# Normalising a plane earlier: two instructions moved in a 25-step factorisation on eight cores

## The chip, the cores and the metric

The program runs on the 8 cores of one Trainium2 chip, one image of the batch on each; the cores do not talk to each other. The metric is the device time of the slowest core in microseconds (us). A core has five engines with a queue of instructions each: TensorE (PE; the loading of its weights is shown as PEld), VectorE (DVE), ScalarE (ACT), GpSimd (POOL) and SyncE (SP), which here only issues DMAs. An engine runs its instructions in the order in which they are written, and semaphores make one engine wait for another.

## The reference

The input is (8, 96, 56, 56). It is layer-normalised over the channels and made non-negative, then 25 steps of a non-negative factorisation run over it, with a grouped 3x3 convolution (4 groups of 24 channels) and its transpose:

```
def body(i, h):
    recon = conv_transpose2d(h, w, padding, groups)
    ratio = x / (recon + EPS)
    h = h * conv2d(ratio, w, padding, groups)
    h = h / (h.sum(axis=1, keepdims=True) + EPS)
    return h
```

The result is added to the input, and a layer norm and a two-layer network with GELU follow. Nearly all of the time goes into the 25 steps.

## The kernel before

**Layout.** A core holds one image. The 96 channels are 4 groups of 24, the 56 rows 4 phases of 14 slots; a *plane* is one group, with 4 x 32 partitions for phase and channel. The rows are cut into two *strips*: A is slots 0 to 6, B slots 7 to 13 (14 with the halo). So there are 8 planes, A0 to A3 and B0 to B3, each 128 partitions by 7 x 56 = 392 elements (448 where the halo counts). Each has a bank of PSUM of its own.

**One iteration.** PE forms the reconstruction (the transposed convolution, L428) from `h` cut into two half-precision parts, a rounded *high* part and the *low* rest, each also in a copy shifted by 64 partitions (`h_odd`). Per plane there are 12 products with the high part and 6 with the low part, in pairs on the two halves of PE's columns. ACT makes a first guess of the reciprocal by Ln and Exp (L662, L668), POOL multiplies it with `x` (L364), DVE refines it and writes the ratio (L901, L907); the ratio, too, is copied shifted by 64 partitions (`r_odd`; for strip B by ACT, L677 and L678). PE convolves it (L469). DVE multiplies it into `h` (`product`, L915). Then the channels are summed: POOL adds three planes (L372, L375), PE sums over partitions with a matrix of -1 (L478 for strip A, in the middle of the convolution of B1; L485 and L489 for strip B, at the start of the next iteration), ACT makes Ln and Exp of it (`sum_seed`, L607 and L610), DVE turns this into the inverse (`channel_inverse`, L928 and L929) and normalises each plane (`normalise`, L932).

**From a normalised plane back to PE.** ACT rounds it into `h_even` (`high_part`, L688). DVE copies the rounded plane shifted into `h_odd` by two copies (`shift_down` L938, `shift_up` L942); for A0 and A3 ACT does this itself from `h` (L694, L698). POOL subtracts the rounded plane for the low part (`low_part`, L380), and SP shifts that by two DMAs (L309, L310), A1 and A2 together, every other plane by itself.

**The order around the change.** All of it is written out by hand, per engine. PE takes, after the sum over strip B: the high parts of A0 and A1, the low part of A0, the high parts of A2 and A3, the low parts of A1, A2, A3, then for each plane of B its high and low part; then the convolutions B0, A0 to A3, B1 to B3. POOL takes the low parts in the order A0 to A3, B0 to B3. On DVE the stretch between the last product of strip B (`product(it, B, 3)`) and the inverse of strip B is where the change lies; on ACT it is the start of an iteration, around `sum_seed(it - 1, B)`. The Ln and Exp wait for PE's sum over strip B (`chan_done`), the rounding for DVE's normalising (`h_ready`).

Of the kernel before, what the change touches and what calls it, by code (L numbers as in the profile page):

```python
# [36 lines left out]
A, B = range(STRIPS)  # L37
# [8 lines left out]
def nth(it, g):  # L46

    return it * GROUPS + g + 1


def build_nnmf_block(nc, x_shifted, x_phases, w_taps, ln_params, w1, b1, w2, b2, out):
# [17 lines left out]
    with ExitStack() as ctx:  # L69
# [63 lines left out]
        def conv_bank(s, g):  # L133
            return bank(GROUPS * s + g, h_size(s))
# [4 lines left out]
        def channel_bank(s):  # L139
            return bank(GROUPS * s + GROUPS - 2, h_size(s))  # L140
# [19 lines left out]
        def h_slots(s):  # L160
            return slice(H_CUT[s], H_CUT[s + 1])
# [4 lines left out]
        def h_size(s):  # L166
            return H_CUT[s + 1] - H_CUT[s]
# [4 lines left out]
        def h_plane(s, g):  # L172
            return h[:, g, h_slots(s), :]
# [426 lines left out]
        def _(act):  # L600
# [5 lines left out]
            def log_exp(src, dst, eps, factor, power, signal):  # L606
                act.activation(dst, src, ACT.Ln, bias=guard[:, eps:eps + 1], scale=factor).then_inc(log_done, 1)  # L607
                logs[0] += 1
                act.wait_ge(log_done, logs[0])
                act.activation(dst, dst, ACT.Exp, scale=power).then_inc(signal, 1)  # L610
# [48 lines left out]
            def recon_log(it, s, g):  # L659
                act.wait_ge(recon_done[s], nth(it, g))  # L660
                eps = G_R if it > 0 else G_R_FIRST
                act.activation(seed_plane(seed, g, s), recon_bank(s, g), ACT.Ln, bias=guard[:, eps:eps + 1],  # L662
                               scale=-1.0).then_inc(recon_logged[s], 1)

            def recon_exp(it, s, g):
                dst = seed_plane(seed, g, s)
                act.wait_ge(recon_logged[s], nth(it, g))
                act.activation(dst, dst, ACT.Exp, scale=-1.0).then_inc(seed_ready[s], 1)  # L668

            def recon_seed(it, s, g):  # L670
                recon_log(it, s, g)
                recon_exp(it, s, g)

            def copy_ratio(it, g):
                a, e = R_CUT[B], R_CUT[B + 1]
                act.wait_ge(ratio_ready[B], nth(it, g))
                act.activation(r_odd[0:64, g, h_slots(B), 1:1 + W], r_even[64:128, g, h_slots(B), 1:1 + W], ACT.Copy)  # L677
                act.activation(r_odd[64:128, g, a - 1:e - 1, 1:1 + W], r_even[0:64, g, a:e, 1:1 + W], ACT.Copy)\  # L678
                    .then_inc(r_by_act, 1)

            def sum_seed(it, s):
                act.wait_ge(chan_done[s], it + 1)
                first = R_CUT[s]
                log_exp(channel_bank(s), norm[:, first:first + h_size(s), :], G_H, -1.0, -1.0, norm_seed_ready)

            def high_part(it, s, g):
                act.wait_ge(h_ready[s], nth(it, g))
                act.activation(h_even[:, g, 0, h_slots(s), 2:2 + W], h_plane(s, g), ACT.Copy)\  # L688
                    .then_inc(hi_ready[s], 1)

            def shift_down(it, g):
                a, e = H_CUT[A], H_CUT[A + 1]
                act.wait_ge(h_ready[A], nth(it, g))
                act.activation(h_odd[64:128, g, 0, a:e, 2:2 + W], h[0:64, g, a:e, :], ACT.Copy)  # L694

            def shift_up(it, g):
                a, e = H_CUT[A], H_CUT[A + 1]
                act.activation(h_odd[0:64, g, 0, a + 1:e + 1, 2:2 + W], h[64:128, g, a:e, :], ACT.Copy)\  # L698
                    .then_inc(hi_by_act, 1)

            for it in range(N_ITER):
                if it > 0:
                    sum_seed(it - 1, B)
                    high_part(it - 1, A, 3)
                    shift_down(it - 1, 3)
                    shift_up(it - 1, 3)
                    high_part(it - 1, B, 0)
                    recon_log(it, A, 0)
                    high_part(it - 1, B, 1)
                    high_part(it - 1, B, 2)  # L710
                    high_part(it - 1, B, 3)
                    recon_exp(it, A, 0)
                    recon_seed(it, A, 1)
                    recon_log(it, A, 2)
                    recon_seed(it, B, 0)
                    recon_exp(it, A, 2)
                else:
                    recon_seed(it, A, 0)
                    recon_seed(it, B, 0)
                    recon_seed(it, A, 1)  # L720
                    recon_seed(it, A, 2)
                recon_seed(it, B, 1)
                copy_ratio(it, 0)
                recon_seed(it, A, 3)
                recon_seed(it, B, 2)
                copy_ratio(it, 1)
                recon_seed(it, B, 3)
                copy_ratio(it, 2)
                copy_ratio(it, 3)
                sum_seed(it, A)  # L730
                if it < LAST:
                    shift_down(it, 0)
                    high_part(it, A, 0)
                    shift_up(it, 0)
                    high_part(it, A, 1)
                    high_part(it, A, 2)
# [31 lines left out]
        def _(dve):  # L768
# [141 lines left out]
            def product(it, s, g):  # L910
                dve.wait_ge(conv_done[s], nth(it, g))
                if it == 0:
                    dve.tensor_scalar(h_plane(s, g), conv_bank(s, g), h_fill, None, ALU.mult).then_inc(u_ready[s], 1)
                else:
                    dve.tensor_tensor(h_plane(s, g), h_plane(s, g), conv_bank(s, g), ALU.mult)\  # L915
                        .then_inc(u_ready[s], 1)
# [14 lines left out]
            def normalise(it, s, g):  # L931
                dve.scalar_tensor_tensor(h_plane(s, g), h_plane(s, g), H_SCALE, channel_bank(s),  # L932
                                         ALU.mult, ALU.mult).then_inc(h_ready[s], 1)
# [11 lines left out]
            def shift_high(it, s, g):  # L945
                shift_down(it, s, g)
                shift_up(it, s, g)
# [6 lines left out]
            for it in range(N_ITER):  # L954
                newton(it, A, 0)
                if it > 0:
                    newton(it, A, 1)
                    shift_high(it - 1, B, 3)
                ratio(it, A, 0)
                newton(it, B, 0)  # L960
                ratio(it, B, 0)
                if it == 0:
                    conv_weights()
                    newton(it, A, 1)
                ratio(it, A, 1)
                newton(it, B, 1)
                if it == 0:
                    ratio(it, B, 1)
                    normalise_x(A, 2)
                    normalise_x(B, 2)  # L970
                    newton(it, A, 2)
                else:
                    newton(it, A, 2)
                    ratio(it, B, 1)
                ratio(it, A, 2)
                if it == 0:
                    normalise_x(A, 3)
                    normalise_x(B, 3)
                newton(it, A, 3)
                ratio(it, A, 3)  # L980
                newton(it, B, 2)
                ratio(it, B, 2)
                product(it, B, 0)
                product(it, A, 0)
                newton(it, B, 3)
                ratio(it, B, 3)
                for g in range(1, GROUPS):
                    product(it, A, g)
                total(it)
                if it == LAST:  # L990
                    channel_inverse(it, A)
                else:
                    product(it, B, 1)
                    channel_inverse(it, A)
                    normalise(it, A, 0)
                    product(it, B, 2)
                    normalise(it, A, 1)
                    normalise(it, A, 2)
                    product(it, B, 3)
                    shift_high(it, A, 1)  # L1000
                    normalise(it, A, 3)
                    shift_high(it, A, 2)
                    channel_inverse(it, B)
                    normalise(it, B, 0)
                    normalise(it, B, 1)
                    normalise(it, B, 2)
                    shift_high(it, B, 0)
                    normalise(it, B, 3)
                    shift_high(it, B, 1)
                    shift_high(it, B, 2)  # L1010
# [69 lines left out]
```

## Time and profile before

| | |
|---|---|
| Time, median of 3 runs | 915.53 us (912.54 to 917.45) |
| The profiled execution | 916.28 us |
| Its span on the slowest core (core 0) | 914.5 us (cores: 904.4 to 914.5) |
| PE busy | 863.6 us, 94% of the span |
| DVE busy | 684.2 us, 75% |
| ACT busy | 565.0 us, 62% |
| POOL busy | 486.9 us, 53% |
| Mean granted clock of TensorE, core 0 | 0.985 of full |

The span goes from the first to the last instruction of a core; the time has some 1.8 us more around it. PE's busy time is that of pipelined products and does not tell by itself how near PE is to its limit; whether it stood still is seen from the waits. An engine with a busy share of 50 to 75% can still be the last to finish something for which PE waits. Each of the 24 repetitions with a successor lasts about 32 us, and the stretch that the change touches lies around 360 us in the iteration that the rows below show.

### The profile page before, as it was taken

The numbers are of one execution on the slowest core, as the hardware profiler recorded it, in microseconds if no ns is written. First come the engines' busy times: TensorE is split into PE (matmuls) and PEld (weight loads), VectorE is DVE, ScalarE is ACT, GpSimd is POOL, SyncE is SP. The second block draws the span as 40 slices with busy tenths as digits, with TensorE's granted clock in tenths as the row PEclk, the third lists the DMA queues.
The fourth block names the chain that finished last, engine by engine and source line by source line (L and its number), as shares of the span: only waits on it lengthen the run. The fifth ranks groups of instructions, "written<-read, shape, count | busy, mean of one in ns | idle before, by whom it ended". The sixth has DMA issues, their size and how long they took to land.

```text
span 914.5 us, 17058 instructions; the slowest of 8 cores (904.4 to 914.5 us)
## 1 busy us (share of the span) xinstructions
PE 863.6 (94%) x6536; PEld 422.3 (46%) x6536; DVE 684.2 (75%) x1328; ACT 565.0 (62%) x1064; POOL 486.9 (53%) x512
## 2 busy tenths in 40 slices
PE   7879999999999999999999999999999999999688
PEld 3425445544544544454454455445445444544234
DVE  5868778877977887797687778779778777877631
ACT  2737567666756765675585677567568566756252
POOL 2137556655755655675575566557557556655000
PEclk9989999999999999999999999999999999999799
DMA  4032113212211321221131122122113112212142
GB/s 114 6 100 65 39 43 74 48 42 57 65 41 42 73 47 43 57 62 38 47 73 38 40 69 52 39 56 64 38 45 73 43 38 66 55 40 51 70 152 77
DMA packets 57857, 52.11 MB, mean 57 GB/s; under 512 B 15440, under 2 KB 57520, under 8 KB 57648
## 3 DMA queue, kind: packets, MB, share of 16 engines
q1 hardware_dynamic: 51552, 48.31, 21.5%
q10 hardware_dynamic: 6224, 2.71, 1.2%
q8 instruction: 51, 0.84, 0.4%
q14 instruction: 30, 0.25, 0.1%
HBM read 6.63 MB, written 4.42 MB: 12 GB/s over the span
## 4 chain that ended last, share of the span: by engine, by line
PE 65%; DMA 11%; DVE 8%; POOL 7%; ACT 5%; issue 2%; SPq 2%; DVEq 0%; POOLq 0%
PE ps L469 35%; PE ps L428 21%; DMA h_odd<-h_even 8%; POOL h_even L380 4%; PE ps L414 3%; PE ps L478 2%; DVE h L932 2%; DVE h L915 2%; POOL usum L375 1%; POOL xseed L364 1%; DVE ps L929 1%; SPq L309 1%; DVE ps L928 1%; PE ps L590 1%; DMA xn<-in_x_shifted_dram 1%
## 5 line engine op out<-in xcount | busy, mean ns | idle before, releaser
L469 PE MATMUL ps<-r_even,wt_c 128*64 128x392 f32 x1200 | 407.8, 495 | 6.1 <-ACT r_odd L678 3.7
L469 PE MATMUL ps<-r_odd,wt_c 128*64 128x392 f32 x1200 | 408.0, 495 | 0.0
L428 PE MATMUL ps<-h_odd,wt_t 128*64 128x392 f16 (+1 forms) x1728 | 323.0, 345 | 16.2 <-DMA h_odd<-h_even 16.1
L428 PE MATMUL ps<-h_even,wt_t 128*64 128x392 f16 (+1 forms) x1728 | 323.0, 345 | 0.0
L364 POOL TENSOR_TENSOR xseed<-xn,seed 128x392 f32<-128x392 f32 (+1 forms) x200 | 214.7, 1090 | 107.9 <-ACT seed L668 97.4
L469 PEld LDWEIGHTS ps<-r_even,wt_c 128*64 128x64 f32 x1200 | 163.0, 137 | 207.3 <-issue 190.7
L428 PEld LDWEIGHTS ps<-h_odd,wt_t 128*64 128x64 f16 x1728 | 185.1, 109 | 147.3 <-DMA h_odd<-h_even 29.9
L380 POOL TENSOR_TENSOR h_even<-h,h_even 128x392 f16<-128x392 f32 x192 | 167.7, 889 | 62.2 <-ACT h_even L688 61.6
L915 DVE TENSOR_TENSOR h<-h,ps 128x392 f32<-128x392 f32 x192 | 105.3, 559 | 110.7 <-PE ps L469 110.1
L428 PEld LDWEIGHTS ps<-h_even,wt_t 128*64 128x64 f16 x1728 | 185.4, 109 | 1.0
L469 PEld LDWEIGHTS ps<-r_odd,wt_c 128*64 128x64 f32 x1200 | 163.3, 137 | 20.8 <-issue 20.8
L907 DVE SCALAR_TENSOR_TENSOR r_even<-ps,xseed 128x392 f32<-128x392 f32 x200 | 117.0, 595 | 37.5 <-POOL xseed L364 33.9
L607 ACT ACTIVATE norm<-ps,guard 128x392 f32<-128x392 f32 (+1 forms) x56 | 33.0, 589 | 152.4 <-PE ps L478 126.7
L372 POOL TENSOR_TENSOR usum<-h 128x392 f32<-128x392 f32 x50 | 50.9, 1017 | 140.7 <-DVE h L915 133.6
L688 ACT ACTIVATE h_even<-h 128x392 f16<-128x392 f32 x192 | 95.9, 524 | 44.6 <-DVE h L932 43.7
L662 ACT ACTIVATE seed<-ps,guard 128x392 f32<-128x392 f32 (+1 forms) x200 | 119.0, 600 | 5.6 <-PE ps L428 2.7
L901 DVE SCALAR_TENSOR_TENSOR ps<-ps,seed 128x392 f32<-128x392 f32 x200 | 114.7, 595 | 2.2 <-ACT seed L668 1.4
L668 ACT ACTIVATE seed<-seed 128x392 f32<-128x392 f32 (+1 forms) x200 | 107.7, 550 | 4.8
L932 DVE SCALAR_TENSOR_TENSOR h<-h,ps 128x392 f32<-128x392 f32 x200 | 105.3, 558 | 3.2
L942 DVE COPY h_odd<-h_even 64x392 f16<-64x392 f16 x144 | 80.5, 559 | 1.9
L375 POOL TENSOR_TENSOR usum<-usum,h 128x392 f32<-128x392 f32 x50 | 50.8, 1017 | 53.5 <-DVE h L915 49.8
L677 ACT ACTIVATE r_odd<-r_even 64x392 f32<-64x392 f32 x100 | 53.0, 530 | 38.5 <-DVE r_even L907 37.2
(80 smaller groups left out, 582.0 us busy)
## 6 DMA issues: line engine op xcount, KB each, us to landing
h_odd<-h_even SPq DMA_DIRECT2D x288, 52.5 KB, 2.0
r_odd<-r_even SPq DMA_DIRECT2D x100, 101.5 KB, 2.1
r_odd<-r_even SPq DMA_DIRECT2D x100, 87.0 KB, 2.2
h_odd<-h_even SPq DMA_DIRECT2D x48, 105.0 KB, 2.3
x_res<-in_x_phases_dram SPq DMA_DIRECT2D x1, 1568.0 KB, 7.1
y_scratch<-h SPq DMA_DIRECT2D x2, 784.0 KB, 7.7
n_scratch<-xn SPq DMA_DIRECT2D x2, 784.0 KB, 5.2
m_n<-n_scratch SPq DMA_DIRECT2D x8, 147.0 KB
```

The lines of the kernel that those rows point to most:

```text
L364: pool.tensor_tensor(seed_plane(xseed, g, s), xn_plane(s, g), seed_plane(seed, g, s), ALU.mult)\
L380: pool.tensor_tensor(low, h_plane(s, g), high, ALU.subtract).then_inc(lo_ready[s], 1)
L428: last = pe.matmul(dst[tile:tile + 64], wt_t[:, w_part, g, kx, :, :] .rearrange("p a b -> p (a b)"), src[:, g, h_part, a:e, col:col + W], ...
L469: last = pe.matmul(dst[tile:tile + 64], wt_c[:, g, kx, :, :].rearrange("p a b -> p (a b)"), src[:, g, a:e, kx:kx + W], start=kx == 0, stop ...
L662: act.activation(seed_plane(seed, g, s), recon_bank(s, g), ACT.Ln, bias=guard[:, eps:eps + 1], scale=-1.0).then_inc(recon_logged[s], 1)
L668: act.activation(dst, dst, ACT.Exp, scale=-1.0).then_inc(seed_ready[s], 1)
L688: act.activation(h_even[:, g, 0, h_slots(s), 2:2 + W], h_plane(s, g), ACT.Copy)\
L901: dve.scalar_tensor_tensor(prod, prod, -eps, seed_plane(seed, g, s), ALU.add, ALU.mult)\
L907: dve.scalar_tensor_tensor(r_even[:, g, r_slots(s), 1:1 + W], recon_bank(s, g), 2.0, seed_plane(xseed, g, s), ALU.add, ALU.mult).then_inc( ...
L915: dve.tensor_tensor(h_plane(s, g), h_plane(s, g), conv_bank(s, g), ALU.mult)\
L932: dve.scalar_tensor_tensor(h_plane(s, g), h_plane(s, g), H_SCALE, channel_bank(s), ALU.mult, ALU.mult).then_inc(h_ready[s], 1)
L942: dve.tensor_copy(h_odd[0:64, g, 0, a + 1:e + 1, 2:2 + W], h_even[64:128, g, 0, a:e, 2:2 + W])\
```

## The change

Two calls change their places, one on ACT and one on DVE. Instructions, operands and semaphores are the same; a plane's rounding on ACT still waits for its normalising on DVE.

```
@@ (ACT)
             for it in range(N_ITER):
                 if it > 0:
+                    high_part(it - 1, A, 3)
                     sum_seed(it - 1, B)
-                    high_part(it - 1, A, 3)
                     shift_down(it - 1, 3)
                     shift_up(it - 1, 3)
                     high_part(it - 1, B, 0)
@@ (DVE)
                     normalise(it, A, 1)
                     normalise(it, A, 2)
                     product(it, B, 3)
+                    normalise(it, A, 3)
                     shift_high(it, A, 1)
-                    normalise(it, A, 3)
                     shift_high(it, A, 2)
                     channel_inverse(it, B)
                     normalise(it, B, 0)
```

On DVE, from the last product of strip B to the inverse of strip B, the kernel before has (L915 `product`, L938 and L942 the two copies of `shift_high`, L932 `normalise`, L928 and L929 the inverse):

```order
L915 TENSOR_TENSOR h<-h,ps 128x392 [waits conv_done_b]
L938 COPY h_odd<-h_even 64x7x56 [waits hi_ready_a]
L942 COPY h_odd<-h_even 64x7x56
L932 SCALAR_TENSOR_TENSOR h<-h,ps 128x392
L938 COPY h_odd<-h_even 64x7x56 [waits hi_ready_a]
L942 COPY h_odd<-h_even 64x7x56
L928 SCALAR_TENSOR_TENSOR ps<-ps,norm 128x392 [waits norm_seed_ready]
```

The normalising of A3 stood between the copies of A1 and those of A2. The changed kernel has at the same place:

```order
L915 TENSOR_TENSOR h<-h,ps 128x392 [waits conv_done_b]
L932 SCALAR_TENSOR_TENSOR h<-h,ps 128x392
L938 COPY h_odd<-h_even 64x7x56 [waits hi_ready_a]
L942 COPY h_odd<-h_even 64x7x56
L938 COPY h_odd<-h_even 64x7x56 [waits hi_ready_a]
L942 COPY h_odd<-h_even 64x7x56
L928 SCALAR_TENSOR_TENSOR ps<-ps,norm 128x392 [waits norm_seed_ready]
```

The normalising now stands ahead of all four copies, which follow each other without anything between them.

On ACT, at the turn from one iteration to the next, the kernel before has (L688 the rounding `high_part`, L607 and L610 the Ln and Exp of strip B's sum, L694 and L698 the shifted copies of A3):

```order
L688 ACTIVATE h_even<-h 128x7x56 [waits h_ready_a] x2
L607 ACTIVATE norm<-ps,guard 128x392 [waits chan_done_b]
L610 ACTIVATE norm<-norm 128x392 [waits log_done]
L688 ACTIVATE h_even<-h 128x7x56 [waits h_ready_a]
L694 ACTIVATE h_odd<-h 64x7x56 [waits h_ready_a]
L698 ACTIVATE h_odd<-h 64x7x56
L688 ACTIVATE h_even<-h 128x7x56 [waits h_ready_b]
```

A1 and A2 were rounded ahead of the Ln, A3 behind the Exp. The changed kernel has:

```order
L688 ACTIVATE h_even<-h 128x7x56 [waits h_ready_a] x3
L607 ACTIVATE norm<-ps,guard 128x392 [waits chan_done_b]
L610 ACTIVATE norm<-norm 128x392 [waits log_done]
L694 ACTIVATE h_odd<-h 64x7x56 [waits h_ready_a]
L698 ACTIVATE h_odd<-h 64x7x56
L688 ACTIVATE h_even<-h 128x7x56 [waits h_ready_b]
```

A3 is rounded together with A1 and A2, and only its shifted copies stay behind the Exp. On PE, POOL and SP the order is the same as before.

## Rows read from the trace of the kernel before

**Rows 1.** The page: its head, and busy time of each engine.
```profile
span 914.5 us, 17058 instructions; the slowest of 8 cores (904.4 to 914.5 us)
...
PE 863.6 (94%) x6536; PEld 422.3 (46%) x6536; DVE 684.2 (75%) x1328; ACT 565.0 (62%) x1064; POOL 486.9 (53%) x512
```

**Rows 2.** Waits of PE: line, waited for, us in total, times, longest us.
```profile
PE ps L428 <- DMA h_odd<-h_even: 16.1, 22, 1.3
```

**Rows 3.** Chain of waits, first and last sum over strip A: start us, us, what.
```profile
66.13 0.88 PE ps L478 x4
...
841.75 0.90 PE ps L478 x4
```

**Rows 4.** Chain of waits, 258 to 291 us.
```profile
258.34 0.88 PE ps L478 x4
...
265.39 13.29 PE ps L428 x144
...
290.04 0.88 PE ps L478 x4
```

**Rows 5.** Chain of waits, 419 to 453 us.
```profile
419.20 0.88 PE ps L478 x4
...
452.27 0.87 PE ps L478 x3
```

**Rows 6.** Timeline of ACT around 278 us: start us, us, instructions, idle before.
```profile
277.88 0.58 ACT L678 ACTIVATE r_odd<-r_even 64x448 f32<-64x448 f32 x1
```

**Rows 7.** Timeline of PE around 278 us.
```profile
278.52 0.54 PE L469 MATMUL ps<-r_even,wt_c 128*64 128x392 f32 x1
```

**Rows 8.** Timeline of DVE, 360 to 364 us.
```profile
360.28 0.56 DVE L915 TENSOR_TENSOR h<-h,ps 128x392 f32<-128x392 f32 x1 [0.23 <-PE ps L469]
360.88 0.29 DVE L938 COPY h_odd<-h_even 64x392 f16<-64x392 f16 x1
361.19 0.83 DVE L942 COPY h_odd<-h_even 64x392 f16<-64x392 f16 x1
362.04 0.56 DVE L932 SCALAR_TENSOR_TENSOR h<-h,ps 128x392 f32<-128x392 f32 x1
362.64 0.27 DVE L938 COPY h_odd<-h_even 64x392 f16<-64x392 f16 x1
362.92 0.27 DVE L942 COPY h_odd<-h_even 64x392 f16<-64x392 f16 x1
363.22 0.57 DVE L928 SCALAR_TENSOR_TENSOR ps<-ps,norm 128x392 f32<-128x392 f32 x1
```

**Rows 9.** Timeline of POOL, 361 to 365 us (low parts A1 to A3).
```profile
361.00 1.72 POOL L380 TENSOR_TENSOR h_even<-h,h_even 128x392 f16<-128x392 f32 x2
...
363.50 0.88 POOL L380 TENSOR_TENSOR h_even<-h,h_even 128x392 f16<-128x392 f32 x1 [0.77 <-ACT h_even L688]
```

**Rows 10.** Timeline of ACT, 360 to 369 us.
```profile
360.32 0.95 ACT L688 ACTIVATE h_even<-h 128x392 f16<-128x392 f32 x2
361.85 0.59 ACT L607 ACTIVATE norm<-ps,guard 128x392 f32<-128x392 f32 x1 [0.58 <-PE ps L489]
362.47 0.53 ACT L610 ACTIVATE norm<-norm 128x392 f32<-128x392 f32 x1
...
365.04 0.53 ACT L688 ACTIVATE h_even<-h 128x392 f16<-128x392 f32 x1 [0.52 <-DVE h L932]
...
368.17 0.53 ACT L688 ACTIVATE h_even<-h 128x392 f16<-128x392 f32 x1 [1.29 <-DVE h L932]
```

**Rows 11.** Timeline of PE, 362 to 368 us.
```profile
362.65 0.34 PE L428 MATMUL ps<-h_odd,wt_t 128*64 128x392 f16 x1
...
367.12 0.36 PE L428 MATMUL ps<-h_odd,wt_t 128*64 128x392 f16 x1 [0.73 <-DMA h_odd<-h_even]
```

**Rows 12.** DMA queues, 364.6 to 366.0 us: packets, MB, share of 16 engines.
```profile
q8 instruction: 1, 0.02, 5.3%
```

**Rows 13.** Chain of waits, 653 to 662 us.
```profile
657.58 3.58 DMA h_odd<-h_even
```

More of the change, by code:

```diff
@@ L702, in _ @@
                 if it > 0:
+                    high_part(it - 1, A, 3)
                     sum_seed(it - 1, B)
-                    high_part(it - 1, A, 3)
                     shift_down(it - 1, 3)
@@ L999, in _ @@
                     product(it, B, 3)
+                    normalise(it, A, 3)
                     shift_high(it, A, 1)
-                    normalise(it, A, 3)
                     shift_high(it, A, 2)
```

## The prediction, made before the changed kernel ran

> **What bounds the kernel now.** I read the page first: TensorE (PE) is busy for 94% of a span of 914.5 us [rows 1], so the question is what ends PE's few waits. The list of waits comes second: in the loop PE waits for one thing of any size, the DMA that brings shifted low halves into `h_odd`, 16.1 us in 22 waits [rows 2]. That is under one wait in each of the 24 iterations with a successor, so the third view is the length of an iteration. L478 (the sum over strip A) runs once in each; the first and the last of 25 stand 841.75 - 66.13 = 775.62 us apart [rows 3], 32.32 us on average. The 24 distances are not equal: the shortest is 290.04 - 258.34 = 31.70 us, where PE goes through all 144 transposed products without a break [rows 4], the longest 452.27 - 419.20 = 33.07 us [rows 5]. So 31.70 us is the floor, and on average 0.62 us of waiting stands above it. In the iteration that I follow below, that wait is 0.73 us, ahead of the low part of A's second plane [rows 11], and beside the strip shifts one packet of instructions stood in the DMA queues just then [rows 12].
>
> The fourth reading is what holds the floor. In the shortest iteration ScalarE (ACT) ends the last copy of B's first ratio (L678) at 277.88 + 0.58 = 278.46 us [rows 6], and PE starts on the convolution that reads it at 278.52 us [rows 7]. There are 0.06 us between them. In an iteration at the floor, then, two chains end together: PE's own work, and the chain strip B's inverse, its normalising, rounding, the seeds, the ratio, that copy. Whatever delays the second delays the iteration as soon as it exceeds the wait that PE has anyway.
>
> **The change, part by part.** No instruction is added or removed, on any engine; two move. On VectorE (DVE) the product that normalises A's plane 3 goes ahead of the two copies for plane 1. On ACT the rounding of that plane goes ahead of the Ln and Exp of strip B's sum.
>
> *DVE.* Before: the last product of strip B ends at 360.84 us, two copies for plane 1 take 0.29 and 0.83 us, the normalising 0.56 us, two copies for plane 2 0.27 us each, and B's inverse starts at 363.22 us [rows 8]. The same kind of copy takes 0.27 or 0.83 us, and GpSimd (POOL) says when. POOL runs its low parts of A's planes 1 and 2 back to back from 361.00 to 362.72 us [rows 9], so about 361.00 to 361.88 and 361.84 to 362.72. The copy that began at 361.19 ended at 362.02, which is 0.14 us after the first of these; the two copies at 362.64 and 362.92, beside the end of the second and the gap behind it, ran at 0.27 us. A copy that meets a running POOL operation ends about 0.13 us after it.
>
> After: the normalising has no wait, so it follows the product at the pitch of such pairs, about 360.76 to 361.32 us. The first copy starts at about 361.35, inside POOL's plane 1, and ends at 361.88 + 0.13 = 362.01. The second starts at 362.03, inside POOL's plane 2, and ends at 362.72 + 0.13 = 362.85. Now comes the gap in which the last two copies used to run. POOL's fourth low part began at 363.50 us because it waited 0.77 us for ACT's rounding of plane 3 [rows 9]. That rounding now comes at about 361.35 to 361.88: ACT ends planes 1 and 2 at 361.27 [rows 10], and the plane is normalised at 361.32. So POOL has its operand in time and goes straight on, about 362.68 to 363.56 us, and the gap is gone. The third copy, from 362.87, ends at 363.56 + 0.13 = 363.69; the fourth, with POOL idle, at 363.98. B's inverse starts at about 364.01 us instead of 363.22: **0.79 us later**.
>
> The Trainium skill (SBUF — State Buffer, Who interferes with whom) has the pair of ports that VectorE and GpSimd share as an exclusive lock for a whole instruction, on whichever side starts first. The rows agree for the copies; by the rule POOL's fourth low part would also stand behind the second copy, some 0.13 us, the delay would be 0.92 us and the sum some 24 x 0.13 = 3.1 us larger. In rows 9 POOL's two operations take 1.72 us together with a copy let in at either end, 0.86 each, so I see no such price on POOL and stay at 0.79.
>
> Bounds of this delay: if POOL's fourth operation found no copy in its way, the third copy would cost 0.27 us and the delay would be 363.22 less 363.46, so 0.24 us; if all four copies cost 0.83 us it would be 361.35 + 4 x 0.85 = 364.75, so 1.5 us. I take 0.79, since each of its steps is one of the two rows 0.27 and 0.83.
>
> *ACT.* The Ln of B's sum started at 361.85 us and the Exp ended at 362.47 + 0.53 = 363.00 [rows 10]. The rounding ahead of it ends at about 361.88, so the Ln slips by 0.1 us at most; the seed is ready by 363.1, and DVE does not ask for it before 364.01. Cost nothing, covered by DVE being late by more.
>
> *What is behind DVE.* B's three normalisings wait for that inverse; ACT's rounding of B's plane 0 waited 0.52 us for DVE at 365.04 and that of plane 3 1.29 us at 368.17 [rows 10]. POOL's low parts of B wait for that ACT. All of them are led by DVE, so all move by 0.79 us, the ratio copy L678 with them, and the SP queue's shifts for B too. The SP queue otherwise gains: A's plane 3 is shifted some 0.35 us earlier, as it is now queued right behind planes 1 and 2.
>
> *PE.* Its high part of A's plane 1 stands at 362.65 us [rows 11] and needs the second copy, now 362.85 and a semaphore: a new wait of about 0.25 us. It lies in the same iteration as the 0.79 us and ahead of it, so it is part of that wait and not added to it.
>
> **The sum.** The floor of an iteration goes from 31.70 to 31.70 + 0.79 = 32.49 us. If every iteration came to just that, 24 x 32.49 = 779.76 us stand against 775.62: +4.1 us. But 7 of the 24 distances are above 32.49 already, by 1.9 us together, for the sake of a late DMA that the change does not remove. If they keep their length: 4.1 + 1.9 = **+6.0 us**. The other 17, with 0.0 to 0.7 us of wait above the floor, are filled up to 32.49. Head and tail of the program are untouched. The profiled execution took 916.28 us; with 6.0 it would take 922.3. It stands 0.75 us above the median of the runs shown, 915.53, so on that the forecast is **921.5 us**, +0.65%.
>
> **Rivals.**
> 1. *The waits add up.* The new wait at A's plane 1 comes ahead of the late DMA; if that DMA moves with PE, each longer iteration becomes longer by 0.25 us instead of keeping its length. The 7 long ones and the 9 or so just under 32.49 then pay: 6.0 + about 1.7 = +7.7 us, 923.2 us. For it: in rows 12 the packet of instructions stands between the shifts, and PE's progress decides when it is fetched. Against: the shift of planes 1 and 2 is issued by POOL's pace, which stays.
> 2. *The blocked copies stay at two.* If the third copy slips in ahead of POOL's fourth operation, the delay is 0.24 us, the floor 31.94 us, and most iterations wait longer than that anyway: between -1 and +1 us, 915.5 us. For it: a copy at 360.88 got in between two POOL operations for 0.29 us [rows 8]. Against: that one started just as an operation ended.
> 3. *It gains, as the chain shortens.* In the iterations where PE last waits for A's plane 3, the chain runs over Ln, Exp, rounding and low part to a DMA of 3.58 us [rows 13]. With the shift 0.35 us earlier, 7 such iterations give 7 x 0.35 = 2.5 us, 913.0 us; if these waits go altogether, some 6 us, 909.5 us. It decides if DVE's delay stays under the mean wait of 0.62 us. Against: 0.79 is more than 0.62.
>
> **How the numbers follow.** I give the forecast 0.65, rival 1 0.10, rival 2 0.15, rival 3 0.10. A measurement of this kernel tells about 0.5% from no change, so 910.9 to 920.1 us is "within". The forecast spreads by some 1.7 us about 921.5 (its low end, +4.1, is 919.6), so three quarters of it are slower; with rival 1: 0.65 x 0.75 + 0.10 = 0.59 slower. Within: the rest of the forecast, rival 2 and most of rival 3: 0.16 + 0.15 + 0.03, 0.34. Faster: 0.07. The forecast alone spans 919 to 924; 8 in 10 over all cases needs 914.5 to 924.5, with rival 2 and the mild end of rival 3 taken in.
>
> **What would show it.** Right: in each iteration the copies L938 and L942 behind the normalising take about 0.66, 0.83, 0.83 and 0.27 us; B's inverse L928 starts some 0.8 us later against PE's first transposed product; POOL's four low parts of A run without a gap; the shortest distance between two L478 is 32.4 to 32.5 us; a wait of PE at the high part of A's plane 1 of about 0.25 us appears, and ACT's copy L678 again ends just ahead of the convolution in most iterations. Wrong: if the shortest distance stays at 31.7 us, DVE was not held up, and step one fails; if the shortest rises and the time does not, the late DMAs have gone from the long iterations, and the term of 1.9 us and more fails.

## The result, and the profile after

The changed kernel takes 922.48 us, the median of three executions (922.45 to 923.03), against 915.61 us for the kernel before (four executions, 912.54 to 917.45). The ratio is **1.0083, 95% interval 1.0053 to 1.0112**: slower, by 0.5 to 1.1%. A fourth execution of the changed kernel took 940.33 us (922.75 us is the median with it), as the cores of one die were granted a lower clock in it; such executions are left out of every ratio and every median in this document. The forecast was 921.5 us.

The page of the changed kernel, head, busy times and the shares of the chain that ended last:

```profile
span 920.7 us, 17058 instructions; the slowest of 8 cores (914.9 to 920.7 us)
...
PE 872.5 (95%) x6536; PEld 416.9 (45%) x6536; DVE 701.8 (76%) x1328; ACT 563.4 (61%) x1064; POOL 485.9 (53%) x512
...
PE 59%; DVE 15%; DMA 10%; POOL 7%; ACT 5%; issue 2%; SPq 2%; DVEq 0%; POOLq 0%
```

The chain of the kernel before had these shares:

```profile
PE 65%; DMA 11%; DVE 8%; POOL 7%; ACT 5%; issue 2%; SPq 2%; DVEq 0%; POOLq 0%
```

Against [rows 1], PE's share has not moved enough to tell anything. DVE is busy for 17.6 us more with the same 1328 instructions. In the chain DVE holds 15% (8% before) and PE 59% (65% before): DVE has taken over part of the path.

The step that the change forecast is read on DVE. Its timeline in the iteration that answers to [rows 8] (start us, us, instruction, idle before):

```profile
361.87 0.56 DVE L915 TENSOR_TENSOR h<-h,ps 128x392 f32<-128x392 f32 x1 [0.23 <-PE ps L469]
362.35 0.56 DVE L932 SCALAR_TENSOR_TENSOR h<-h,ps 128x392 f32<-128x392 f32 x1
362.93 0.66 DVE L938 COPY h_odd<-h_even 64x392 f16<-64x392 f16 x1
363.60 0.83 DVE L942 COPY h_odd<-h_even 64x392 f16<-64x392 f16 x1
364.46 0.81 DVE L938 COPY h_odd<-h_even 64x392 f16<-64x392 f16 x1
365.29 0.27 DVE L942 COPY h_odd<-h_even 64x392 f16<-64x392 f16 x1
365.59 0.57 DVE L928 SCALAR_TENSOR_TENSOR ps<-ps,norm 128x392 f32<-128x392 f32 x1
```

The four copies take 0.66, 0.83, 0.81 and 0.27 us; forecast were 0.66, 0.83, 0.83 and 0.27. PE starts on the iteration's transposed products at 363.21 us in this execution and at 361.63 us in the one before; L928 comes 2.38 us behind that, against 1.60. The inverse is **0.78 us later**, 0.79 was forecast.

POOL and ACT in the same stretch, to be held against [rows 9] and [rows 10]:

```profile
361.75 3.39 POOL L380 TENSOR_TENSOR h_even<-h,h_even 128x392 f16<-128x392 f32 x4
...
368.01 1.77 POOL L380 TENSOR_TENSOR h_even<-h,h_even 128x392 f16<-128x392 f32 x2 [2.87 <-ACT h_even L688]
```

```profile
361.90 1.57 ACT L688 ACTIVATE h_even<-h 128x392 f16<-128x392 f32 x3
363.43 0.59 ACT L607 ACTIVATE norm<-ps,guard 128x392 f32<-128x392 f32 x1
364.05 0.53 ACT L610 ACTIVATE norm<-norm 128x392 f32<-128x392 f32 x1
...
367.40 0.53 ACT L688 ACTIVATE h_even<-h 128x392 f16<-128x392 f32 x1 [1.73 <-DVE h L932]
```

POOL's four low parts of A stand in one row without a gap, and the gap of 0.77 us, in which the last two copies used to run at 0.27 us each, is gone. ACT rounds three planes in a row, and its Exp ends at 364.58 us, a full microsecond before DVE asks for the seed. Behind DVE everything is late: ACT's first rounding of B waits 1.73 us for it (0.52 before).

The floor is read in the chain of waits, 619.5 to 652.6 us (start us, us, what):

```profile
619.82 0.88 PE ps L478 x4
...
629.08 0.59 DVE ps L928
...
632.91 2.00 DMA h_odd<-h_even
...
634.96 6.01 PE ps L428 x60
...
652.25 0.54 PE ps L478
```

The shortest distance is now 652.25 - 619.82 = 32.43 us (31.70 in [rows 4]), and this iteration, the shortest of the core, runs over DVE's inverse and the shift of B0's low part, where in the kernel before PE went through all its products without a break. In the next one the chain ends as forecast, in ACT's last copy of the ratio:

```profile
680.76 0.59 ACT r_odd L678
681.34 0.04 issue
681.39 3.51 PE ps L469 x20
```

PE's waits on core 0, against [rows 2] (line, waited for, us in total, times, longest us):

```profile
PE ps L428 <- DMA h_odd<-h_even: 10.3, 16, 1.1
...
PE ps L469 <- DMA r_odd<-r_even: 2.0, 4, 0.6
...
PE ps L428 <- DVE h_odd L942: 0.7, 4, 0.2
```

The wait for shifted low halves has fallen from 16.1 to 10.3 us, part of it now being covered by the longer floor. The wait at the high part of A1 for the copy L942 is there; measured by the pitch of the products, that is, by the distances between their starts, it is 0.26 us in each of the 24 iterations (this view lists only four of them). The row in the middle was not forecast: PE waits in the *convolution*, for the shifted ratio of a plane of A.

First and last sum over strip A, to be held against [rows 3]:

```profile
62.82 0.88 PE ps L478 x4
...
847.42 0.90 PE ps L478 x4
```

The loop takes 784.60 us on core 0, 9.0 us more than before. The span of core 0 rose only by 5.7 us, from 914.5 to 920.2, as the loop began 3.3 us earlier in this execution (62.82 against 66.13 us). On the other cores the start moved little: over the eight cores the loop begins at 62.06 us on average before and at 62.64 after. The mean of the eight cores tells the change best: the loop grew from 774.54 to 783.88 us, **+9.3 us**.

### The profile page after: what moved, and what is told of

Same layout as the page of the kernel before. It is cut to its first block, busy times and chain, and to the rows that moved or that the text cites. A ratio compares the mean times of both kernels' runs of the same rounds, so it can differ in the third digit from the quotient of the medians.

```text
span 920.7 us, 17058 instructions; the slowest of 8 cores (914.9 to 920.7 us)
## 1 busy us (share of the span) xinstructions
PE 872.5 (95%) x6536; PEld 416.9 (45%) x6536; DVE 701.8 (76%) x1328; ACT 563.4 (61%) x1064; POOL 485.9 (53%) x512
## 4 chain that ended last, share of the span: by engine, by line
PE 59%; DVE 15%; DMA 10%; POOL 7%; ACT 5%; issue 2%; SPq 2%; DVEq 0%; POOLq 0%
PE ps L469 36%; PE ps L428 15%; DMA h_odd<-h_even 6%; DVE h L932 3%; POOL h_even L380 3%; PE ps L414 3%; DVE h_odd L938 3%; POOL xseed L364 3%; PE ps L478 2%; DVE h_odd L942 2%; DMA r_odd<-r_even 2%; DVE h L915 2%; DVE ps L929 2%; DVE ps L928 2%; SPq L309 1%
## 5 line engine op out<-in xcount | busy, mean ns | idle before, releaser
L469 PE MATMUL ps<-r_even,wt_c 128*64 128x392 f32 x1200 | 409.3, 496 | 8.2 <-ACT r_odd L678 3.7
L469 PE MATMUL ps<-r_odd,wt_c 128*64 128x392 f32 x1200 | 409.6, 496 | 0.0
L428 PE MATMUL ps<-h_odd,wt_t 128*64 128x392 f16 (+1 forms) x1728 | 331.0, 345 | 11.7 <-DMA h_odd<-h_even 6.7
L428 PE MATMUL ps<-h_even,wt_t 128*64 128x392 f16 (+1 forms) x1728 | 331.0, 345 | 0.0
L469 PEld LDWEIGHTS ps<-r_even,wt_c 128*64 128x64 f32 x1200 | 159.8, 136 | 228.7 <-issue 195.9
L428 PEld LDWEIGHTS ps<-h_odd,wt_t 128*64 128x64 f16 x1728 | 182.3, 109 | 156.0 <-DMA h_odd<-h_even 24.1
L380 POOL TENSOR_TENSOR h_even<-h,h_even 128x392 f16<-128x392 f32 x192 | 166.7, 889 | 81.9 <-ACT h_even L688 81.4
L915 DVE TENSOR_TENSOR h<-h,ps 128x392 f32<-128x392 f32 x192 | 105.2, 559 | 105.7 <-PE ps L469 105.7
L428 PEld LDWEIGHTS ps<-h_even,wt_t 128*64 128x64 f16 x1728 | 182.2, 109 | 0.6
L469 PEld LDWEIGHTS ps<-r_odd,wt_c 128*64 128x64 f32 x1200 | 159.8, 136 | 3.5 <-issue 3.5
L688 ACT ACTIVATE h_even<-h 128x392 f16<-128x392 f32 x192 | 96.3, 526 | 75.5 <-DVE h L932 72.6
L607 ACT ACTIVATE norm<-ps,guard 128x392 f32<-128x392 f32 (+1 forms) x56 | 33.0, 589 | 129.3 <-PE ps L478 120.1
L932 DVE SCALAR_TENSOR_TENSOR h<-h,ps 128x392 f32<-128x392 f32 x200 | 105.1, 557 | 2.5
L942 DVE COPY h_odd<-h_even 64x392 f16<-64x392 f16 x144 | 80.4, 559 | 1.9
```

The costliest lines, as they stand in the source:

```text
L380: pool.tensor_tensor(low, h_plane(s, g), high, ALU.subtract).then_inc(lo_ready[s], 1)
L428: last = pe.matmul(dst[tile:tile + 64], wt_t[:, w_part, g, kx, :, :] .rearrange("p a b -> p (a b)"), src[:, g, h_part, a:e, col:col + W], ...
L469: last = pe.matmul(dst[tile:tile + 64], wt_c[:, g, kx, :, :].rearrange("p a b -> p (a b)"), src[:, g, a:e, kx:kx + W], start=kx == 0, stop ...
L942: dve.tensor_copy(h_odd[0:64, g, 0, a + 1:e + 1, 2:2 + W], h_even[64:128, g, 0, a:e, 2:2 + W])\
```

## The experiments

The theory: strip B's inverse on DVE is late by what the blocked copies cost, and that raises the floor; ACT's half matters only because it removes POOL's gap. The rivals: it is PE's new wait at A1 (rival 1 of the forecast, the waits add up); or it is where PE's instruction fetches fall, beside which PE's late shifts stand in the trace. Distances, waits and delays are worked out from the starts of L478, L428, L469 and L928 in the traces, those of the table below as means over the eight cores.

**One half at a time.** The DVE hunk alone, then the ACT hunk alone:

```
dve_only:                          act_only:
  product(it, B, 3)                +high_part(it - 1, A, 3)
 +normalise(it, A, 3)               sum_seed(it - 1, B)
  shift_high(it, A, 1)             -high_part(it - 1, A, 3)
 -normalise(it, A, 3)
  shift_high(it, A, 2)
```

> Only the DVE half of the change: A3 is normalised ahead of the four copies, ACT rounds it behind the Ln and Exp as in the kernel before. Theory (POOL's fourth low part holds up the copies): POOL gets A3 only at about 363.5 us of the iteration of rows 8, so the third and fourth copy find it idle and take 0.27 us; strip B's inverse starts 0.24 us later than before and not 0.79, the shortest iteration is about 31.9 us, and since most iterations wait longer than that anyway the time is within 3 us of the kernel before (915.6). Rival (the order on DVE by itself, with the later copies of A1 and PE's new wait for them, is what costs): shortest iteration near 32.4 us, time within 2 us of the changed kernel (922.8).

> Only the ACT half: A3 is rounded ahead of the Ln of strip B's sum, DVE normalises it between the copies as before, at 362.04 to 362.60 us. Theory: ACT's rounding then holds the Ln until about 363.1 us and the Exp until 364.25, so strip B's inverse starts at about 364.28, 1.06 us later than before; the copies stay at 0.29, 0.83, 0.27 and 0.27 us; the shortest iteration is 31.70 + 1.06 = 32.76 us, 24 of them 10.6 us more than the loop of before, and the time 925 to 930 us. Rival (the ACT half costs nothing and all of the loss is DVE's): time within 2 us of the kernel before.

Measured: the DVE half 916.04 us, ratio 1.0025 [1.0004, 1.0046]; the ACT half 928.13 us, 1.0156 [1.0121, 1.0191]. Each ratio here and below is taken against the kernel before on the same chip, whose medians there were 913.31 to 913.94 us. With the DVE half alone the copies and POOL's fourth low part look like this (timelines of DVE and of POOL):

```profile
359.31 0.66 DVE L938 COPY h_odd<-h_even 64x392 f16<-64x392 f16 x1
359.99 0.83 DVE L942 COPY h_odd<-h_even 64x392 f16<-64x392 f16 x1
360.85 0.27 DVE L938 COPY h_odd<-h_even 64x392 f16<-64x392 f16 x1
361.13 0.27 DVE L942 COPY h_odd<-h_even 64x392 f16<-64x392 f16 x1
361.43 0.57 DVE L928 SCALAR_TENSOR_TENSOR ps<-ps,norm 128x392 f32<-128x392 f32 x1
```

```profile
361.46 0.88 POOL L380 TENSOR_TENSOR h_even<-h,h_even 128x392 f16<-128x392 f32 x1 [0.78 <-ACT h_even L688]
```

POOL still waits for ACT, the last two copies run in its gap, and the inverse is 0.24 us late, the lower bound of the delay in the prediction. With the ACT half alone (timelines of ACT and of DVE):

```profile
367.46 0.53 ACT L688 ACTIVATE h_even<-h 128x392 f16<-128x392 f32 x1 [1.37 <-DVE h L932]
367.89 0.57 ACT L607 ACTIVATE norm<-ps,guard 128x392 f32<-128x392 f32 x1
368.50 0.53 ACT L610 ACTIVATE norm<-norm 128x392 f32<-128x392 f32 x1
```

```profile
369.06 0.57 DVE L928 SCALAR_TENSOR_TENSOR ps<-ps,norm 128x392 f32<-128x392 f32 x1 [1.05 <-ACT norm L610]
```

Here the rounding waits 1.37 us for a plane that is still normalised late, the Ln is queued behind it, and DVE waits 1.05 us for the seed. "The ACT half costs nothing" is true only with the DVE half beside it; by itself it is the dearer edit of the two. Its inverse came 1.01 us late, where 1.06 was expected; its loop grew by 14.8 us, more than the 10.6 that the expectation took from the floor alone. Neither half makes the delay of 0.78 us, and the two do not add up (0.24 and 1.01): it takes both to let POOL's fourth operation meet the third copy.

**The changed kernel, with POOL held until the copies are done.** One wait gives POOL's gap back:

```
 def low_part(it, s, g):
     ...
+    if s == A and g == 3:
+        pool.wait_ge(hi_by_dve[A], shifted_by_dve(it, A, 2))
```

> The changed kernel with one wait more: POOL's low part of A3 also waits until DVE has ended the copies of A2. Everything on DVE, ACT and PE is as in the changed kernel. Theory (POOL's operation holds up the third copy): third and fourth copy take 0.27 us, strip B's inverse starts 0.24 us later than before instead of 0.79, the shortest iteration is about 31.9 us, the time within 3 us of the kernel before: 5 us or so come back through a wait that is added. Rival (the copies are long because they follow each other, or for ACT's or PE's traffic beside them): copies, shortest iteration and time as in the changed kernel, 922 us or more.

Measured: 915.65 us, 1.0021 [1.0001, 1.0040]. DVE and POOL, where two added lines move L938, L942, L928 and L380 to L940, L944, L930 and L382:

```profile
356.87 0.65 DVE L940 COPY h_odd<-h_even 64x392 f16<-64x392 f16 x1
357.53 0.83 DVE L944 COPY h_odd<-h_even 64x392 f16<-64x392 f16 x1
358.39 0.27 DVE L940 COPY h_odd<-h_even 64x392 f16<-64x392 f16 x1
358.68 0.27 DVE L944 COPY h_odd<-h_even 64x392 f16<-64x392 f16 x1
358.98 0.57 DVE L930 SCALAR_TENSOR_TENSOR ps<-ps,norm 128x392 f32<-128x392 f32 x1
```

```profile
359.09 0.87 POOL L382 TENSOR_TENSOR h_even<-h,h_even 128x392 f16<-128x392 f32 x1 [0.86 <-DVE h_odd L944]
```

The third copy falls from 0.81 to 0.27 us, and the time above the kernel before of the same chip from 6.9 to 2.3 us (in the loop, from 9.3 to 1.0). PE's wait at the high part of A1 stays as it was, 6.2 us in all. So the blocked third copy is the larger part of the loss, and the new wait at A1 is not.

**The delay by itself.** The kernel before, with one or two more operations of L928's size ahead of it (called repeats below):

```
 def channel_inverse(it, s):
     ...
+    if s == B and it < LAST:
+        for _ in range(N):   # 1 or 2
+            step(dve.scalar_tensor_tensor(norm_strip(work, s, h_size(s)), total, -EPS * H_SCALE, seed_of_it,
+                                          ALU.add, ALU.mult))
```

> The kernel before with one DVE operation more in each of the 24 iterations, ahead of strip B's inverse (its first step written to a place that nobody reads): 0.61 us of delay and nothing else. Theory (an iteration is as long as the later of two chains): the shortest iteration goes up by 0.61 to about 32.3 us, but only iterations that wait less than that pay: by the 24 distances of the kernel before that is +3 us, with what else the lost slack may cost 3 to 6 us. Rival (delays on DVE add to each iteration): 24 x 0.61 = 14.6 us. Rival (DVE is off the path, the loss of the changed kernel has another cause): 0 to 1 us.

> As the run before, with two such DVE operations: 1.22 us of delay. Theory: the floor passes the mean wait, so nearly all is paid from there on: shortest iteration about 32.9 us, 24 x 32.92 - 775.6 = 14.5 us, with the late DMAs that no longer find slack 15 to 19 us. The second operation costs 10 us or more where the first cost 3 to 6. Rival (delays add): 29 us. Rival (DVE off the path): 0 to 2 us.

Measured: 919.19 us, 1.0063 [1.0046, 1.0081], and 930.07 us, 1.0169 [1.0131, 1.0208]. Each repeat makes the inverse 0.60 us later. In the chain of waits the shortest distances with one and with two are:

```profile
158.20 0.88 PE ps L478 x4
...
190.44 0.87 PE ps L478 x3
```

```profile
821.69 0.88 PE ps L478 x4
...
854.54 0.54 PE ps L478
```

These are 32.24 and 32.85 us. A delay of 0.60 us on DVE, with nothing else changed, costs 5.9 us in the median, and two of them 16.3 us, so the second costs 10.4; in the loop they cost 6.9 and 12.1 us. The delay is not paid 24 times over, 14.4 us, as long as it lies below waits that PE has anyway, and comes nearer to that once it exceeds them.

**The instruction fetches moved.** Idle products put in the head of the program, right behind those that warm PE up, which shift every later PE instruction by 96 (12 rounds) or 128 (16):

```
 for _ in range(WARM_UP):
     pe.matmul(ps[:, 0:128], negones[:, :], negones[:, :], start=True, stop=True)
+for _ in range(12):   # or 16
+    for tile in (0, 64):
+        pe.matmul(ps[tile:tile + 64, 0:64], negones[:, tile:tile + 64], negones[:, 0:64],
+                  start=True, stop=True, skip_group_check=True)
```

> The kernel before with 12 more pairs of PE products in the warm-up at the head, into a bank that the first sum overwrites: 96 PE instructions (weight loads and products) more, nothing in the loop is touched. It moves the places of the loop at which PE's packets of instructions are fetched. Theory (the 0.62 us by which the mean iteration is above its floor come from these packets, which stand in the DMA queues when a strip shift is under way): the waits of PE ahead of low parts, 16.1 us on core 0, fall to a half or less, the shortest iteration stays at 31.7 us, the loop gets 4 to 10 us shorter. Rival (the waits come from the shifts' own pace): no change beyond 1 us, waits in the same iterations.

> The changed kernel with the same 12 pairs in the warm-up. Theory: its floor of 32.43 us is DVE's and stays; what is above the floor, about 0.24 us per iteration with the waits for the ratio's shift (r_odd), is from packets and mostly goes: 2 to 5 us less than the changed kernel, and 10 us or so more than the padded kernel before, so that the change costs more where these packets cost less. Rival: no change against the changed kernel.

> The kernel before with 16 pairs in the warm-up instead of 12, 32 PE instructions more than there. With 12 pairs the last 8 iterations still waited ahead of the low part of A0, 6.6 us on core 0, each with a packet of instructions near the start of the iteration. Theory: at 3 to 4 instructions of drift per iteration 32 more move the pattern by about 8 iterations, so these waits mostly go, and the first iterations get small ones ahead of B1's low part; time 1 to 5 us below the run with 12 pairs. Rival (the gain of the 12 pairs was a chance of the head and not of these places): time back at 908 us or more.

Measured: 12 rounds ahead of the kernel before 903.28 us, **0.9881 [0.9857, 0.9905]**; ahead of the changed kernel 918.65 us, 1.0049 [1.0034, 1.0063]; 16 rounds ahead of the kernel before 901.86 us, **0.9865 [0.9846, 0.9885]**. PE's waits on core 0, first the kernel before with 12 rounds, then with 16, then the changed kernel with 12 (L942 stands as L946 there):

```profile
PE ps L428 <- DMA h_odd<-h_even: 5.8, 11, 0.9
```

```profile
PE ps L428 <- DMA h_odd<-h_even: 3.5, 10, 0.5
```

```profile
PE ps L428 <- DMA h_odd<-h_even: 4.8, 10, 0.7
...
PE ps L428 <- DVE h_odd L946: 2.9, 15, 0.2
```

The wait that bounded the kernel, 16.1 us in [rows 2], falls to 5.8 and 3.5 us without any change in the loop, and in the changed kernel the wait for the shifted ratio is gone from the list. Both padded forms of the kernel before beat both kernels; 12 and 16 rounds are not told apart, since their intervals overlap. The places of the waits move as expected: with 12 rounds PE waits 6.6 us ahead of A0's low part, in nine late iterations of core 0; with 16 rounds 0.5 us is left there, and 3.4 us ahead of B1's low part in the first six iterations are new. The padding takes 9.1 us out of the loop of the kernel before (774.54 to 765.45) and 3.6 us out of that of the changed one (783.88 to 780.31). The expectation had the padded changed kernel 10 us or so above the padded kernel before; it is 15.4 us, so the change costs more there than was thought.

All traces together, one execution each, means over the eight cores, in us. "Above" is the loop less 24 times the shortest distance; "convolution" is the sum of PE's waits in L469 of strip A, counted from the starts as what the step from one plane to the next takes above 0.36 us:

| | L928 later by | shortest | loop | above | convolution |
|---|---|---|---|---|---|
| before | 0 | 31.66 | 774.54 | 14.7 | 1.0 |
| DVE half | 0.24 | 31.93 | 778.49 | 12.2 | 1.4 |
| changed, POOL held | 0.24 | 31.89 | 775.57 | 10.2 | 1.3 |
| one repeat | 0.60 | 32.25 | 781.42 | 7.4 | 2.8 |
| **changed** | **0.78** | **32.43** | **783.88** | **5.6** | **3.9** |
| ACT half | 1.01 | 32.66 | 789.35 | 5.5 | 4.2 |
| two repeats | 1.20 | 32.85 | 793.52 | 5.1 | 4.0 |
| before, 96 more | 0 | 31.65 | 765.45 | 5.9 | 0.0 |
| before, 128 more | 0 | 31.65 | 763.74 | 4.1 | 0.1 |
| changed, 96 more | 0.78 | 32.43 | 780.31 | 2.0 | 0.1 |

The shortest distance follows the delay, whatever caused it: 31.66 plus the delay, to 0.03 us. That settles the floor: the change acts through the time at which strip B's inverse begins. It also puts the rivals in their place. The padded changed kernel has the same new wait at A1 (6.2 us in all) and only 2.0 us above its floor, so this wait adds nothing by itself; it lies below the floor. The two runs at a delay of 0.24 us differ by 2.9 us in the loop, all of it above the floor; with one execution each, the cause stays open. Between the two padded kernels the change costs 14.9 us of loop, and between the plain ones 9.3, so on balance 5.5 us of the change was paid for by waits that the kernel before had anyway.

## Why the prediction was right, and where it was not

*DVE* (inverse 0.79 us later): right, 0.78, with each of the four copies within 0.02 us of the forecast. The two halves and the held POOL show the reason too: it is the third copy, and POOL's early fourth operation that it meets. The Trainium skill (SBUF — State Buffer, Who interferes with whom) has the shared ports held for a whole instruction by whichever side issues first, while the other side blocks. By that rule POOL's fourth low part would have come 0.13 us later, and the delay would have been 0.92 us. The four operations of POOL took 3.39 us with copies let in between, 0.85 each, so POOL paid nothing that can be read here.

*ACT* (nothing): right for this change, with a microsecond to spare.

*PE's new wait at A1* (about 0.25 us, not added): right, 0.26 us; the padded changed kernel shows that it is not added. Rival 1 counted it on top of the long iterations, and its 923.2 us is no farther from the measured time than the forecast; but on core 0 the shift of A1 and A2 is issued 1.8 us behind PE's first product in both kernels (its second part), so it did not move with PE. More time did come to stand above the floor than forecast, for the reasons below.

*The floor* (31.70 to 32.49 us): right, 32.43 us on core 0.

*The time above the floor* (7 long iterations "keep their length", 1.9 us; "The other 17 ... are filled up to 32.49"): the second half of this is the step that missed, and with it the size of the term. On core 0 784.60 - 24 x 32.43 = 6.3 us lie above the new floor, where 1.9 were forecast. The 7 long iterations did nearly keep their length: they took 229.3 us together before and take 229.7 after. The 17 others take 554.9 us, where 17 x 32.49 = 552.3 was forecast: they were not just filled up; 8 of them now exceed 32.6 us, up to 33.08. More than half of the 6.3 us, 3.4, is PE's wait in the convolution, which has no step in the prediction. One of these waits on core 1 (timeline of PE; then the DMA queues, 249 to 250.5 us: packets, MB, share of 16 engines):

```profile
252.20 0.51 PE L469 MATMUL ps<-r_even,wt_c 128*64 128x392 f32 x1 [0.50 <-DMA r_odd<-r_even]
```

```profile
q8 instruction: 1, 0.02, 6.4%
```

One instruction packet, 6.4% of 16 engines over 1.5 us, so 1.54 us on one engine, stands beside the shift of the ratio of A2. On this core such a packet begins 17.6 to 18.1 us behind PE's first product of the iteration in 7 iterations. In these 7 the shift's last piece lands at 19.9 to 20.9 us; in the 17 others it lands by 19.1. PE needs it at 20.06 in an iteration without other waits. The same packets stood beside the same shift before, where it landed at up to 20.4 us, but PE then waited 0.34 us at most. Over the eight cores a packet begins 16 to 19 us behind that first product in 81 iterations before and in 84 after, so its presence is not what changed. The difference is in the distance from the shift's issue to PE's need: 3.1 us in an iteration at the floor in both kernels, but up to 3.7 us before, in the iterations in which PE had been held up at A's low parts. The longer floor covers those hold-ups: DVE, and the ratio behind it, are late by 0.78 us in every iteration, PE is no later than DVE, and the slack that a late PE had given to the ratio's shift is gone. Two sets of runs bear on this. A delay on DVE alone, with the order unchanged, brings the convolution's waits: 1.0 us without, 2.8 with one repeat, 4.0 with two. And in the padded changed kernel, where the packets fall elsewhere, they go from 3.9 to 0.1 us at the same delay; no packet begins in that stretch there, on any core. It takes both, the late DVE and the packet beside that shift.

Most of the rest of the 6.3 us stands in iterations in which PE still waits for a late low half of A, and some of these waits grew. In the tenth iteration of core 0 the packet beside the shift of A1 and A2 begins 3.06 us behind PE's first product before and 3.04 us after, but it takes 1.66 us instead of 1.18, and the shift lands at 5.94 us instead of 5.44. PE's new wait has not moved that packet; why it took longer stays open.

*Head and tail* ("untouched"): nearly so by the mean of the cores. But the forecast stood on the slowest core of one execution, whose loop began 4 us later than the mean core's. Its base was high, too: 45 other executions of the kernel before, on three other occasions, have medians of 913.31 to 913.94 us, where the four here have 915.61; against those the changed kernel is 8.5 to 9.2 us slower, and not 6.9. So that the time came within 1 us of the forecast is in part luck: the loop grew by 9.3 us where its sum had 6.0, and a high base hid most of the difference.

*The rivals.* "The blocked copies stay at two" is what the DVE half and the held POOL do (+2.7 and +2.3 us, where the rival had -1 to +1 us): its mechanism exists, but in the changed kernel the third copy is blocked. "It gains" fell: A's low parts come earlier, and the wait for them dropped by 5.8 us on core 0, but the floor rose by more than they gained.

## What to carry to other kernels

Read two things apart: the floor of an iteration (its shortest repetition, and which chain ends last in it) and what stands above it. A delay on a second chain that ends together with the first raised the floor here by its full length, and the waits above the floor paid part of it back; but a wait that vanishes under a new floor may have been the slack of a later transfer, so "the rest is filled up to the floor" has to be checked at every later point where a transfer lands close to its need. And what lies above the floor may have nothing to do with the code at hand: before reordering engines for a transfer that is late now and then, look at what else was in the DMA queues.

## What the runs showed of the hardware

The cost of fetching PE's instructions was not expected. The page counts 51 packets on the instruction queue; on core 1 of the changed kernel each held one DMA engine for 0.9 to 1.7 us, and the ratio's shift of A2 landed 0.8 to 1.8 us later with a packet beside it than without. Shifting PE's instructions by 96 took 9.1 us out of the loop of a kernel of 914 us, and ratios of 0.9881 and 0.9865 came of shifts by 96 and 128. The Trainium skill (Runtime: NRT & Kernel Launch, Instruction fetch mechanics) has instructions streamed in blocks of 16 KiB, with the crossing of a block mostly hidden. The size agrees with the 0.02 MB of the row above. The cost agrees for PE's own stream, as PE's list of waits has none in the loop but those for other engines and for the kernel's transfers; it is not hidden for those transfers that share the engines, and moving the fetches alone took over 1% off the time of the kernel before. The place of a fetch in the iteration drifts: on core 1 of the changed kernel the later of an iteration's two packets begins 12.4 us behind PE's first product in the first iteration and 21.1 us in the last. So an edit ahead of the loop that changes the number of PE's instructions can move the time by as much as the padding did; whether another amount of padding does still better stays open, as only 96 and 128 instructions were run.
